# Decoder block on one core: self keys shifted by one place, V made in the step that uses it, router logits read in place

**Profile.** The page is one execution under the profiler, slowest core; times in us unless marked ns, Lnnn a source line. Parts: engine busy times, 40 slices in busy tenths (PEclk is TensorE's granted clock), DMA queues, the critical chain, the costliest instruction groups (busy, mean ns, idle before and its releaser), DMA issues.

```text
span 1130.9 us, 40204 instructions
## 1 busy us (share of the span) xinstructions
PE 966.9 (85%) x11750; PEld 699.8 (62%) x11751; DVE 891.6 (79%) x2556; ACT 729.7 (65%) x2268; POOL 562.2 (50%) x1174
## 2 busy tenths in 40 slices
PE   4889999999999999999999999999997588888810
PEld 2567666666666676766676666666665356656610
DVE  2589999999999999999999999999886344544448
ACT  3677777777777777777777777777763144444400
POOL 1245455544455544555554555444543177777730
PEclk9999999999999999999999999999998599999965
DMA  5000000000000000000000000000010233333349
GB/s 174 11 16 21 21 18 21 21 18 23 19 18 23 18 19 23 18 21 21 18 21 21 18 22 20 18 23 18 14 48 20 69 105 102 104 105 102 104 155 320
DMA packets 69215, 55.15 MB, mean 49 GB/s; under 512 B 10433, under 2 KB 63425, under 8 KB 69185
## 3 DMA queue, kind: packets, MB, share of 16 engines
q1 hardware_dynamic: 50944, 31.58, 10.0%
q0 software_dynamic: 8704, 17.91, 4.8%
q10 hardware_dynamic: 9536, 5.30, 1.6%
HBM read 32.66 MB, written 24.20 MB: 50 GB/s over the span
## 4 chain that ended last, share of the span: by engine, by line
PE 46%; DVE 21%; issue 18%; DMA 3%; SPq 2%; DVEq 2%; ACT 1%; POOL 1%; POOLq 0%; ACTq 0%
DVE max_x L744 6%; PE PS L403 6%; PE PS L371 6%; PE PS L359 6%; PE PS L537 4%; PE PS L383 3%; PE PS L483 3%; DVE t_x L776 2%; PE PS L471 2%; PE PS L488 2%; PE PS L492 2%; PE PS L408 2%; PE PS L559 2%; DMA made_rows<-rows_out,rows_in 2%; DVE tn_x L781 2%
## 5 line engine op out<-in xcount | busy, mean ns | idle before, releaser
L962 POOL TENSOR_SCALAR var_ln<-mv_ln 128x1 f32<-128x1 f32 x192 | 36.6, 191 | 301.4 <-DVE mv_ln L736 296.8
L1012 POOL DMA_INDIRECT made_rows<-rows_out,rows_in x144 | 138.1, 959 | 65.1 <-issue 38.8
L998 POOL DMA_INDIRECT sent_rows<-rows_sent,row_i x128 | 130.9, 1023 | 61.2 <-issue 42.0
L751 DVE TENSOR_TENSOR z_x<-PS,max_x 128x960 f32<-128x960 f32 x128 | 148.0, 1157 | 2.4
L596 ACT ACTIVATE e_x<-PS 120x512 f32<-120x512 f32 x256 | 145.6, 635 | 6.0 <-PE PS L371 5.7
L371 PE MATMUL PS<-pack_first,z_x 128*120 128x128 f32 x1024 | 147.5, 277 | 2.4 <-DVE z_x L751 2.4
L744 DVE TENSOR_REDUCE max_x<-PS 128x8 f32<-128x960 f32 x128 | 147.2, 1150 | 2.7 <-PE PS L359 2.5
L359 PE MATMUL PS<-k_x,q_x 32*128 32x480 f32 x512 | 139.3, 620 | 1.9 <-ACT z_s L607 1.9
L371 PEld LDWEIGHTS PS<-pack_first,z_x 128*120 128x120 f32 x1024 | 115.0, 138 | 14.9 <-issue 12.3
L965 POOL TENSOR_TENSOR rstd_ln<-var_ln,minus_half 128x1 f32<-128x1 f32 x192 | 106.7, 556 | 29.8 <-POOL var_ln L962 29.0
L607 ACT ACTIVATE z_s<-PS,nmax_s 128x63 f32<-128x63 f32 x512 | 111.7, 329 | 13.8 <-DVE nmax_s L763 8.0
(11 more groups left out here) (145 smaller groups left out, 2249.0 us busy)
## 6 DMA issues: line engine op xcount, KB each, us to landing
rows_in<-sent_rows SPq DMA_DIRECT2D x144, 64.5 KB, 1.9
back<-made_rows SPq DMA_DIRECT2D x32, 256.0 KB, 5.9
X<-x SPq DMA_DIRECT2D x64, 64.0 KB, 1.8
out<-X ACTq DMA_DIRECT2D x32, 128.0 KB, 5.6
ctx_now<-ctx SPq DMA_DIRECT2D x64, 60.0 KB, 1.8
made_rows<-rows_out,rows_in POOLq DMA_INDIRECT x144, 2.3
w_up<-gate_up SPq DMA_DIRECT2D x1, 2048.0 KB, 7.8
sent_rows<-rows_sent,row_i POOLq DMA_INDIRECT x128
```

What stands on the lines that cost most here:

```text
L751: nc.vector.tensor_tensor(z_x[:, part, :].rearrange("p (b h) k -> p b h k", b=2), SC[1 - half][:, :, 0:4 * SK].rearrange("p b (h k) -> p b ...
L998: nc.gpsimd.indirect_dma_start(sent[:, :], bass.IndirectOffsetOnAxis(row_i[:, s:s + 1], 0), rows_sent[:, s, :], None).then_inc(S["f_sent"] ...
L1012: nc.gpsimd.indirect_dma_start(made[:, :], bass.IndirectOffsetOnAxis(rows_in[:, u, a, D:W].bitcast(U32), 0), rows_out[:, u, a, :], None).t ...
```

**Old kernel.**

| | before |
|---|---|
| median of 3 runs | 1132.41 us |
| the profiled execution's own time | 1132.77 us |
| its span | 1130.9 us |
| PE busy | 966.9 us (85%) |
| DVE busy | 891.6 us (79%) |
| ACT busy | 729.7 us (65%) |
| POOL busy | 562.2 us (50%) |
| PE, DVE, ACT, POOL busy in 400 to 600 us | 190.05, 182.76, 155.57, 101.91 us |
| granted TensorE clock in 400 to 600 us | 1.00 |
| one step, from DVE's L835 at 400.66 us to the next at 413.65 us | 12.99 us |

**Reference program.**

```python
# self-attention: 8 query heads, 2 key heads, head size 16, window 32
mask = (j <= i) & (j > i - WIN)
scores = jnp.where(mask, scores, FP16_MIN)
m = jnp.maximum(scores.max(axis=-1, keepdims=True), sink_bias)
e = jnp.exp(scores - m)
sink = jnp.exp(sink_bias - m)
attn = e / (e.sum(axis=-1, keepdims=True) + sink)
out = jnp.einsum('bhqk,bhkd->bhqd', attn, v)
...
# the block
x = x + self_attn(layernorm(x))
x = x + cross_attn(layernorm(x), ctx)      # 16 heads of 8, 120 keys
logits = layernorm(x) @ router_w.T
top_vals, top_idx = top_k(logits, 2)
x = sum over the 2 experts of sigmoid(top_val) * expert(xn) + shared(xn)   # xn = layernorm(x)
x = x + that
```

**Modification.** V of the self-attention leaves stage "sproj", at the end of a step, and is made in stage "self" of the step that uses it, after the shared expert's matmuls and ahead of the second cross scores. It waits there for the first half of `z_x`, because it writes M3. ScalarE copies it, without the bias; the bias goes through the output projection into `b_so` once. The keys move by one place, so that the sink takes the last of the 64 places, and the copies to `z_s` and `v_s` start at the first. The logits go to columns 256 to 271 of M0; `max` and `max_index` read them there, the first ahead of `cross_less(0)`, the second behind it. The sum of the cross residual goes ahead of `cross_less(1)`.

```diff
-    r = np.arange(2 * WIN)
+    r = np.arange(1, 2 * WIN + 1)
...
-    small[:, 43] = p % (2 * WIN) != 0
+    small[:, 43] = np.where(p % (2 * WIN) == SINK, -1.0, 0.0)
...
 # TensorE, set-up
-            pe.transpose(M1[:, P:2 * P], bx_v, ident[:]).then_inc(S["xo_bT"], 1)
-            pe.wait_ge(S["xo_b"], 1)
-            pe.matmul(M1[:, 0:D], tn_x[:], w_xo[:], start=True, stop=True).then_inc(S["xo_ps"], 1)
+            pe.transpose(M1[:, P:2 * P], bx_v, ident[:])
+            pe.transpose(M1[:, 2 * P:3 * P], t_x[:, 0:P], ident[:]).then_inc(S["xo_bT"], 1)
             pe.wait_ge(S["xo_b"], 2)
+            pe.matmul(M1[:, 0:D], tn_x[:], w_xo[:], start=True, stop=True)
+            pe.matmul(M1[:, 3 * P:3 * P + D], oT_s[:], w_so[:], start=True, stop=True).then_inc(S["xo_ps"], 1)
+            pe.wait_ge(S["xo_b"], 4)
...
 # TensorE, step
-                                           k_s[64 * kv:64 * kv + 64, :, b:b + 2 * WIN], start=False, stop=True, tile_position=(64 * kv, b))
+                                           k_s[64 * kv:64 * kv + 64, :, b + 1:b + 1 + 2 * WIN], start=False, stop=True, tile_position=(64 * kv, b))
...
-                    pe.matmul(M1[:, 0:E], xT_f[:], w_router[:], start=True, stop=True).then_inc(S["f_lg_ps"], 1)
-                if runs("ffn", i):
-                    wait(pe, "f_logit", n_f)
+                    read(("s_done", b_s, 1), ("f_topi", b_f, 1))
+                    pe.matmul(M0[:, 2 * P:2 * P + E], xT_f[:], w_router[:], start=True, stop=True).then_inc(S["f_lg_ps"], 1)
+                if runs("ffn", i):
                     for c in range(4):
                         mm = pe.matmul(M1[:, c * P:(c + 1) * P], w_shared[:, c * P:(c + 1) * P], xT_f[:], start=True, stop=True)
                     mm.then_inc(S["f_gu_ps"], 1)
+                if runs("self", i):
+                    if runs("cross", i):
+                        wait_part(pe, "x_z", n_x, 2, 0)
+                    read(("f_base", b_f, 1), ("x_v", b_x, 1), ("s_v", b_s, 1))
+                    for b in range(P // WIN):
+                        for hl in range(2):
+                            mm = pe.matmul(M3[64 * hl:64 * hl + 64, b * KV * HD:(b + 1) * KV * HD], xT_s[:, b * WIN + 1:(b + 2) * WIN + 1], w_sv[:],
+                                           start=True, stop=True, tile_position=(0, 64 * hl))
+                    mm.then_inc(S["s_v_ps"], 1)
                 if runs("cross", i):
                     read(("s_z", n_s, 1), ("x_z", b_x, 2))
                     cross_scores(1)
...
                     wait_part(pe, "x_z", n_x, 2, 0)
+                    wait(pe, "s_v", n_s)
                     pe.matmul(M3[0:SK, 0:P], xcT[:, P:P + SK], w_xv[:], start=True, stop=True).then_inc(S["x_v_ps"], 1)
...
                     wait(pe, "x_oT", n_xo)
+                    wait(pe, "f_topi", n_f)
                     pe.matmul(M0[:, 0:D], oT_x[:], w_xo[:], start=True, stop=True).then_inc(S["x_out_ps"], 1)
...
                     cross_transposes(2)
-                if runs("sproj", i):
-                    read(("f_base", n_f, 1), ("x_v", n_x, 1), ("s_v", b_sp, 1))
-                    for b in range(P // WIN):
-                        for hl in range(2):
-                            mm = pe.matmul(M3[64 * hl:64 * hl + 64, b * KV * HD:(b + 1) * KV * HD], xT_s[:, b * WIN:(b + 2) * WIN], w_sv[:],
-                                           start=True, stop=True, tile_position=(0, 64 * hl))
-                    mm.then_inc(S["s_v_ps"], 1)
...
 # ScalarE, step
-                        z = nc.scalar.activation(z_s[:, h, 1:], SC[0][:, h // 4, (h % 4) * 2 * WIN + 1:(h % 4 + 1) * 2 * WIN], ACT.Identity, bias=nmax_s[:, h:h + 1])
+                        z = nc.scalar.activation(z_s[:, h, 0:SINK], SC[0][:, h // 4, (h % 4) * 2 * WIN:(h % 4) * 2 * WIN + SINK], ACT.Identity, bias=nmax_s[:, h:h + 1])
                     z.then_inc(S["s_z"], 1)
                 if runs("xproj", i):
                     normed("ln2", 1, ("x_T_ps", before("xproj", i), 1))
+                if runs("self", i):
+                    wait(act, "s_v_ps", n_s)
+                    wait(act, "s_pv", before("self", i))
+                    for hl in range(2):
+                        v = nc.scalar.copy(v_s[64 * hl:64 * hl + SINK, :, :, hl * HD:(hl + 1) * HD], M3[64 * hl:64 * hl + SINK, 0:P].rearrange("p (b h d) -> p b h d", h=KV, d=HD))
+                    v.then_inc(S["s_v"], 1)
...
 # VectorE, step
                     wait(dve, "f_lg_ps", n_f)
-                    wait(dve, "f_topi", b_f)
-                    nc.vector.tensor_copy(logit[:], M1[:, 0:E]).then_inc(S["f_logit"], 1)
+                    wait(dve, "f_gate", b_f)
+                    passed(dve)
+                    met(dve)
+                    nc.vector.max(top[:], M0[:, 2 * P:2 * P + E]).then_inc(S["f_top"], 1)
                 if runs("cross", i):
                     cross_less(0)
+                if runs("ffn", i):
+                    wait(dve, "f_top", n_f)
+                    passed(dve)
+                    met(dve)
+                    nc.vector.max_index(top_i[:], top[:], M0[:, 2 * P:2 * P + E]).then_inc(S["f_topi"], 1)
...
-                if runs("ffn", i):
-                    met(dve)
-                    wait(dve, "f_logit", n_f)
-                    wait(dve, "f_gate", b_f)
-                    nc.vector.max(top[:], logit[:]).then_inc(S["f_top"], 1)
                 if runs("ln1", i):
                     statistics("ln1", i, ("x_in", done("ln1", i), 16))
-                if runs("ffn", i):
-                    met(dve)
-                    wait(dve, "f_top", n_f)
-                    nc.vector.max_index(top_i[:], top[:], logit[:]).then_inc(S["f_topi"], 1)
...
                     cross_max(1)
-                if runs("cross", i):
-                    cross_less(1)
                 if runs("xout", i):
                     wait(dve, "x_out_ps", n_xo)
                     wait(dve, "x_xb", n_xo)
                     nc.vector.tensor_tensor(tile(X, "xout", i), M0[:, 0:D], xb_x[:], ALU.add).then_inc(S["x_done"], 1)
+                if runs("cross", i):
+                    cross_less(1)
...
-                if runs("sproj", i):
-                    wait(dve, "s_v_ps", done("sproj", i))
-                    wait(dve, "s_pv", n_s)
-                    for hl in range(2):
-                        rows = slice(64 * hl, 64 * hl + 64)
-                        v = nc.vector.scalar_tensor_tensor(out=v_s[rows, :, :, hl * HD:(hl + 1) * HD], in0=M3[rows, 0:P].rearrange("p (b h d) -> p b h d", h=KV, d=HD), scalar=not_sink[rows, :],
-                                                           in1=b_vm[rows, :].rearrange("p (a h d) -> p a h d", a=1, h=KV).to_broadcast([64, P // WIN, KV, HD]), op0=ALU.mult, op1=ALU.add)
-                    v.then_inc(S["s_v"], 1)
...
 # GpSimd, step
-                    nc.gpsimd.tensor_tensor(z_s[:, :, 0:1], nmax_s[:].rearrange("p (h a) -> p h a", a=1), sink.rearrange("p (h a) -> p h a", a=1).to_broadcast([P, H, 1]), ALU.add).then_inc(S["s_z0"], 1)
+                    nc.gpsimd.tensor_tensor(z_s[:, :, SINK:], nmax_s[:].rearrange("p (h a) -> p h a", a=1), sink.rearrange("p (h a) -> p h a", a=1).to_broadcast([P, H, 1]), ALU.add).then_inc(S["s_z0"], 1)
...
-                    nc.gpsimd.tensor_tensor(xb_s[:], tile(X, "self", i), b_o[:], ALU.add).then_inc(S["s_xb"], 1)
+                    nc.gpsimd.tensor_tensor(xb_s[:], tile(X, "self", i), b_so[:], ALU.add).then_inc(S["s_xb"], 1)
```

More of the change, by code:

```diff
@@ L37 @@
 WIN = 32
+SINK = 2 * WIN - 1
 XH, XD = 16, 8
@@ L59 @@
 AHEAD = 4
-CONSTANTS = 14
+CONSTANTS = 16
 EARLY = 6
@@ L131, in decoder_program @@
         block_no, step_no = small[:, 0:2], small[:, 42:43]
-        not_sink = small[:, 43:44]
+        less_sink = small[:, 43:44]
         minus_half = sb("minus_half", [P, 1])
         dest = sb("dest", [P, TILES, 2], U32)
-        bk_half = sb("bk_half", [P, 4]); bxk_half = sb("bxk_half", [P, 4]); minus_sink = sb("minus_sink", [P, 1]); b_vm = sb("b_vm", [P, KV * HD]); b_xo = sb("b_xo", [P, D])
+        bk_half = sb("bk_half", [P, 4]); bxk_half = sb("bxk_half", [P, 4]); minus_sink = sb("minus_sink", [P, 1]); b_so = sb("b_so", [P, D]); b_xo = sb("b_xo", [P, D])
         ones_s = sb("ones_s", [P, 32])
@@ L145, in decoder_program @@
         rows_sent = sb("rows_sent", [P, 2, W])
-        xT_s = sb("xT_s", [P, WIN + P]); q_s = sb("q_s", [P, P]); k_s = sb("k_s", [P, 4, WIN + P])
+        xT_s = sb("xT_s", [P, WIN + P + 1]); q_s = sb("q_s", [P, P]); k_s = sb("k_s", [P, 4, WIN + P + 1])
         v_s = sb("v_s", [P, P // WIN, KV, 32])
@@ L159, in decoder_program @@
         xT_f = sb("xT_f", [P, P]); th_f = sb("th_f", [P, SH]); g_f = sb("g_f", [P, SH]); h_f = sb("h_f", [P, SH])
-        logit = sb("logit", [P, E]); top = sb("top", [P, 8]); top_i = sb("top_i", [P, 8], U32);
+        top = sb("top", [P, 8]); top_i = sb("top_i", [P, 8], U32);
         hot = sb("hot", [P, 2, E], F16); base = sb("base", [P, E]); place = sb("place", [P, E])
```

(22 more changed lines are left out.)

**Effect.** The edit cost 2.0% of the run time.

The kernel after takes 1155.07 us, the median of 4 runs (1153.87 to 1157.2); the kernel before, in 4 runs, takes 1132.83 us (1131.51 to 1133.56). The ratio is 1.0205 with a 95% interval of 1.019 to 1.0221: slower by 22 us.

The account below looks back on a forecast made before the run. A loop through TensorE, VectorE and ScalarE was taken to bound the step: 0.7 us delay less 0.3 slack, about 0.35 to 0.4 us a step, 20 to 24 us over 60-odd steps, set-up under 1; 1152 us, 1130 to 1164.

Parts of the forecast that it names:

- That less work would not help: In the steps: 0.71 us of copies off VectorE and no logit copy shorten the loop little; VectorE still awaits logits.
- V's delay of the second cross scores: On TensorE, V waits for the first z_x, so the second cross scores start 0.7 us later after the logits.
- The slack of the ScalarE chain: From q_s to ln3 on ScalarE, before ln3's transpose: some 0.3 us a step, taken off the 0.7 us delay.
- The larger set-up: Ahead of the steps: adds under 1 us to the kernel's time.
- The other side: ScalarE has more slack or V is hidden; VectorE's loop saves 0.1 to 0.3 us a step: about 1120 us; faster 0.15.

**Why the prediction was right.**

The time (1152 us forecast, 1155.07 measured) and the reason both held; that the sum came so near is in part luck, as the sizes below show.

**The main cause.** V's matmuls were put between the router's logits and the second cross scores, behind the first z_x (the cross scores less their maximum, on VectorE), which itself waits for the logits. The second cross scores start 2.58 us after the router's matmul in place of 1.84. All projections follow them on TensorE, and from q_s on ScalarE works 5.13 us without a gap to ln3, the normalised input of the router, whose transpose leads to the next logits. This loop was 12.68 us long before, 0.31 us under the step of 12.99, and is 13.31 us after, equal to the measured step. Three runs show it. With nothing but ln3 normalised ahead of ln1 on ScalarE the kernel took 1143.83 us for 1155.07. With V behind the second cross scores it took 1139.58 us, and with V back where it was (and copied by VectorE) 1132.25 us, the time of the kernel before (1132.77 in the same runs). What V's place and the engine of its copy each have in the last 7.3 us was not separated.

**That less work would not help.** The forecast was that taking 0.71 us of copies a step off VectorE, the logit copy, and a 0.35 us wait off TensorE brings little, because VectorE still waits for the logits ahead of the first z_x. It held: in 600 us of steps VectorE is busy 505.33 us for 549.53, and in each step it stands idle 0.83 us just there. The plainest proof is the kernel with V back at the end of the step: it has the shorter copies, no logit copy, and no wait of the shared expert's matmuls, and it takes 1132.25 us for 1132.77. One thing the forecast did not see. "Still waits" holds for the kernel after; in the kernel before VectorE was not idle for the logits, since its own round, with the copies to v_s in it, was as long as the way over the logits (12.99 us both). With the router's max moved behind that z_x, and nothing else, the kernel took 1119.32 us: the wait had held up both loops of the kernel after, and without it the change would have been 1.1% faster than the kernel before.

The Trainium skill, in Perfetto Trace Analysis, section "Identifying the Most-Contended Engine", says to optimise the engine with the highest occupancy first; for TensorE it goes by the matmuls' share of peak and by weight loads, not by busy time. Of the figures read here VectorE's was the highest (549.53 of 600 us busy; TensorE's weight loads 413.14). This case does not follow it: VectorE was relieved (to 505.33 us), TensorE's weight loads fell too (to 398.10), and the kernel lost 2%, since the step was set by a loop through several engines. The same page, section "Optimization Strategy", says to find the gaps and ask which semaphore ends them. That agrees, with one warning from this trace: of TensorE's three gaps in a step after, the largest (0.61 us for z_x) and the smallest (0.16 for ln3) lie on the loop that sets the step, and the one between (0.53 for oT_s) does not. The size of a gap does not tell.

**The sizes.** V's delay of the second cross scores was put at 0.7 us and measured 0.74. The slack of the ScalarE chain was put at some 0.3 us and is 0.31. The way from the scores to q_s became 0.11 us shorter (4.28 for 4.39), which was not foreseen, so a step in the middle grew by 0.32 us where 0.35 to 0.4 had been said. Over the 63 steps from first to last reciprocal the growth was 23.4 us, for a forecast of 20 to 24, but only 18.0 us of it come from the 55 steps in the middle. Another 4.2 us come from the first five, which the forecast did not treat apart; 3.1 of them are one step while the pipeline fills, in which TensorE stands 2.45 us ahead of V for z_x. So the agreement to 3 us is luck in part: a growth a little too large for each step stood in for the filling.

**The term that was furthest off.** The larger set-up was to add under 1 us; the time up to the first reciprocal, which holds the set-up and the first steps, grew by 1.7 us (27.0 for 25.3 us). Which part of it grew was not traced.

**The other side.** The way to be faster was said to be that ScalarE's chain has more slack, and that then the loop through VectorE alone gives back 0.1 to 0.3 us a step, for about 1120 us. That was judged too kindly: with ln3 ahead of ln1 on ScalarE only the loop from z_x over VectorE, the output projection and the next logits binds, and the step was 13.07 us, 0.08 more than before and not less. The logits reach z_x later (0.77 us for 0.71), and with V ahead of the scores the cross residual's sum waits 0.1 us. So with slack on ScalarE alone the kernel is still slower, 1143.83 us. What the forecast left out was that this loop too goes over the logits. Once z_x no longer waited for them, VectorE's own round did give back 0.3 us a step (12.69 us) and the kernel took 1119.32 us.

**What to carry to other kernels.**

Where several engines pass a step around, add up each loop from start to start, leaving out any time in which a piece could have started earlier. The loop that then still equals the step is the one that binds (any closed chain does if its slack is counted in), and what the others fall short by is all the room there is for moving work into them. Before work is moved to a place where an engine "waits anyway", ask what in-order work of the other engines hangs behind it; here 0.6 us of matmuls moved by half a step cost 0.3 us of every step, though TensorE and VectorE were both less busy. Look at the filling too, where such a wait can be longer: 2.45 us here for 0.61. And an instruction that waits for another engine should stand behind the work that doesn't need it: 1155 us became 1119 by one such swap.

**What the runs showed that I had not expected.**

- From the router's matmul to the max that reads its result is 0.64 to 0.65 us in the four traces where VectorE stands waiting ahead of it, while the logit copy of the kernel before started 0.52 us after it, though VectorE was busy until just then. Between the wait for the logits and the max the change also places a semaphore increment and one more wait, and the instruction is another. Which of these makes the 0.13 us was not tried.
- max_index right behind max waits 0.15 us for it (403.28 to 403.60 in the run with max behind z_x), nearly as long as the max itself takes (0.17); with z_x between the two this time was hidden.
- ScalarE was busy 81% of the time and never waited in the stretch that bound the kernel; its share of the span (67%) was the lowest of the three engines of the loop.
